# A graph layer's messages: three bf16 pieces or one fp32 word for the sums by node

## What was changed

A message is kept as one fp32 word. `MSG_REST` goes, with its six semaphore hand-overs a block; the selection matrix is fp32; the window sum is an fp32 matmul of 64 columns in each of the four column tiles, for each of the four sets; `ADD` reads the sum straight from PSUM, with no reduction of three pieces before it. `PRE` gets a wait of its own for the messages of the block before, whose input it overwrites.

```diff
-        msg = [sb(f"msg{i}", [P, J, PIECES, F]) for i in range(2)]
-        msg_top = [m[:, :, :, :].bitcast(BF16)[:, :, :, 1::2] for m in msg]
-        sel = [sb(f"sel{i}", [P, J, Q], BF16) for i in range(2)]
-        sel_x = sb("sel_x", [P, J, Q], BF16)
+        msg = [sb(f"msg{i}", [P, J, F]) for i in range(2)]
+        sel = [sb(f"sel{i}", [P, J, Q]) for i in range(2)]
+        sel_x = sb("sel_x", [P, J, Q])
...
-        psA = [t[:, 0:PIECES * FQ].rearrange("p (c f) -> p c f", c=PIECES) for t in psT[1:3]]
+        psA = [t[:, 0:FQ] for t in psT[1:3]]
...
                 for j in range(sets):
                     for t in range(P // Q):
-                        last = nc.tensor.matmul(psA[par][t * Q:(t + 1) * Q, :, :], s[:, j, :],
-                                                msg_top[par][:, j, :, t * FQ:(t + 1) * FQ],
+                        last = nc.tensor.matmul(psA[par][t * Q:(t + 1) * Q, :], s[:, j, :],
+                                                msg[par][:, j, t * FQ:(t + 1) * FQ],
                                                 start=(j == 0), stop=(j == sets - 1), tile_position=(0, t * Q))
...
             def AGG(b, par, before=None, sets=J):
-                pe.wait_ge(mlo_done, 2 * b + 2)
+                pe.wait_ge(msg_done, 2 * b + 2)
...
-            def MSG_HI(b, par):
+            def MSG(b, par):
                 for q in range(2):
                     act.wait_ge(pre_done, 2 * b + q + 1)
-                    nc.scalar.activation(msg[par][:, 2 * q:2 * q + 2, 0, :], pre[q][:, :, :], ACT.Relu
-                                         ).then_inc(mhi_done, 1)
+                    nc.scalar.activation(msg[par][:, 2 * q:2 * q + 2, :], pre[q][:, :, :], ACT.Relu
+                                         ).then_inc(msg_done, 1)
...
             def PRE(b, half, par, of=psM, halves=range(2)):
                 for q in halves:
+                    if type(b) is not int or b > 0:
+                        dve.wait_ge(msg_done, 2 * b - 1 + q)
                     dve.wait_ge(m2_done, 4 * b + 2 * q + 2)
...
-            def MSG_REST(b, par, first_set=0, sets=J):
-                n = 2 if first_set + sets > J // 2 or b == BLOCKS - 1 else 1
-                by = 2 if sets == J or b == BLOCKS - 1 else 1
-                dve.wait_ge(mhi_done, 2 * b + n)
-                m, top = msg[par], msg_top[par]
-                s = slice(first_set, first_set + sets)
-                for c, done in ((0, mmid_done), (1, mlo_done)):
-                    if c == 1:
-                        dve.wait_ge(mmid_done, 2 * b + n)
-                    nc.vector.tensor_tensor(m[:, s, c + 1, :], m[:, s, c, :], top[:, s, c, :],
-                                            ALU.subtract).then_inc(done, by)
...
-            def sum_pieces(par):
-                return nc.vector.tensor_reduce(summed[par][:, :], psA[par][:, :, :].rearrange("p c f -> p f c"),
-                                               AX.X, ALU.add)
             def ADD(b, par, w, first=False, own=0):
...
                 dve.wait_ge(agg_done, b + 1)
-                sum_pieces(par).then_inc(sum_done, 1)
-                dve.wait_ge(sum_done, b + 1)
...
-                    last = nc.vector.scalar_tensor_tensor(window(w), summed[par][:, :], mask[:, bass.ds(b, 1)], window(w),
+                    last = nc.vector.scalar_tensor_tensor(window(w), psA[par], mask[:, bass.ds(b, 1)], window(w),
                                                           ALU.mult, ALU.add)
```

More of the change, by code:

```diff
@@ L44 @@
 I32 = mybir.dt.int32
-BF16 = mybir.dt.bfloat16
 P = 128
@@ L66 @@
 FQ = F // (P // Q)
-PIECES = 3
 TAILN = NODES - (WIN - 1) * P
@@ L128, in gnn_program @@
         part_q = sb("part_q", [P, 1])
-        summed = [sb(f"summed{i}", [P, FQ]) for i in range(2)]
         ident = sb("ident", [P, P])
@@ L226, in gnn_program @@
         pre_done = sem("pre_done")
-        mhi_done = sem("mhi_done")
-        mmid_done = sem("mmid_done")
-        mlo_done = sem("mlo_done")
+        msg_done = sem("msg_done")
         sel_done = sem("sel_done")
         agg_done = sem("agg_done")
-        sum_done = sem("sum_done")
-        sumx_done = sem("sumx_done")
         added = sem("added")
@@ L674, in _ @@
             HIDDEN(2, 0, "e")
-            MSG_HI(0, 0)
-            MSG_HI(1, 1)
+            MSG(0, 0)
+            MSG(1, 1)
             for b in (3, 4):
@@ L683, in _ @@
                     act.wait_ge(agg_done, 1)
-                MSG_HI(b - 1, (b - 1) % 2)
+                MSG(b - 1, (b - 1) % 2)
             with act.Fori(1, PAIRS) as i:
@@ L689, in _ @@
                     HIDDEN(b, 1 - u, "e")
-                    MSG_HI(b - 1, u)
+                    MSG(b - 1, u)
             b = BLOCKS - 2
@@ L701, in _ @@
             w_hi(WN2_IN, 1, e_in[1], KH, w2["n"][0])
-            MSG_HI(b, 0)
+            MSG(b, 0)
             act.wait_ge(pre_done, 2 * BLOCKS)
-            nc.scalar.activation(msg[1][:, 0:JL, 0, :], pre[0][:, 0:JL, :], ACT.Relu).then_inc(mhi_done, 2)
+            nc.scalar.activation(msg[1][:, 0:JL, :], pre[0][:, 0:JL, :], ACT.Relu).then_inc(msg_done, 2)
             act.wait_ge(m1_done, 4 * BLOCKS - 4)
@@ L854, in ADDX @@
                         dve.wait_ge(aggx_done, before + k)
-                        sum_pieces(par).then_inc(sumx_done, 1)
-                        dve.wait_ge(sumx_done, before + k)
                         w = window_at(w_first, k)
-                        nc.vector.tensor_tensor(window(w), summed[par][:, :], window(w), ALU.add).then_inc(addedx, 1)
+                        nc.vector.tensor_tensor(window(w), psA[par], window(w), ALU.add).then_inc(addedx, 1)
                         with dve.If(more > k):
@@ L997, in two @@
                 w_1 = windows(b - 2)
-                MSG_REST(b - 1, 0)
                 E_LO(b + 2, 1)
@@ L1010, in two @@
                     TR(b + 3, i + 3, 0)
-                MSG_REST(b, 1)
             HID_LO(2, 0)
@@ L1016, in _ @@
             PRE(0, 0, 0)
-            MSG_REST(0, 0)
             PRE(1, 0, 1, of=psM_early)
             TR(4, 2, 0)
-            MSG_REST(1, 1)
             two(0, first=True)
@@ L1037, in _ @@
             w_0 = windows(b - 1)
-            MSG_REST(b - 1, 0, 0, 2)
             w_1 = windows(b)
             PRE(b - 1, b // 2, 0, halves=(1,))
-            dve.wait_ge(mhi_done, 2 * b - 1)
+            dve.wait_ge(msg_done, 2 * b - 1)
             dve.wait_ge(m2_done, J * b + J)
@@ L1046, in _ @@
                                     ).then_inc(pre_done, 2)
-            MSG_REST(b - 1, 0, 2, 2)
-            MSG_REST(b, 1, 0, JL)
             ADD(b - 1, 0, w_0)
```

## The computation

```python
h = relu(layernorm(x))                               # x: 2500 x 256
e = relu(edge @ We1 + be1) @ We2 + be2               # edge: 82500 x 256, hidden 512
msg = relu(h[src] + e)                               # 82500 messages of 256
agg = segment_sum(msg, dst, num_segments=2500)       # dst is sorted
out = x + relu(((1 + eps) * h + agg) @ Wn1 + bn1) @ Wn2 + bn2
```

## Baseline

| | before |
|---|---|
| time, median of 3 runs | 2016.33 us (2016.32 to 2017.16) |
| profiled execution, time | 2017.26 us |
| profiled execution, span | 2015.4 us |
| TensorE busy | 1970.8 us (98%) |
| VectorE busy | 1615.7 us (80%) |
| ScalarE busy | 1168.0 us (58%) |
| GpSimd busy | 831.5 us (41%) |
| VectorE, splitting the messages (L787), 326 instructions | 395.9 us |

### One profiled run, no edit

One profiled execution on the slowest core, in us unless ns is written; L12 is line 12 of the kernel. 1 busy time (PEld: TensorE's weight loads), 2 busy tenths in 40 slices (PEclk: granted clock), 3 DMA queues, 4 the chain that ended last, 5 costly groups with the idle time before them and its releaser, 6 DMA issues.

```text
span 2015.4 us, 46066 instructions
## 1 busy us (share of the span) xinstructions
PE 1970.8 (98%) x14584; PEld 1747.8 (87%) x14585; DVE 1615.7 (80%) x2400; ACT 1168.0 (58%) x1855; POOL 831.5 (41%) x829
## 2 busy tenths in 40 slices
PE   5999999999999999999999999999999999999979
PEld 4888888888888888888888888888888888888868
DVE  7878888887888788788878878887888788888875
ACT  4656655665565566556556655655565566556544
POOL 3534434443444444444444444443444444344420
PEclk9999999999999999999999999999999999999989
DMA  7655554444454444444444444444444444444322
GB/s 178 126 100 101 108 98 83 90 95 86 84 96 91 83 86 97 88 83 96 92 83 85 96 89 83 93 92 86 83 96 92 83 92 93 86 83 93 76 67 82
DMA packets 396740, 186.07 MB, mean 92 GB/s; under 512 B 363684, under 2 KB 375024, under 8 KB 396722
## 3 DMA queue, kind: packets, MB, share of 16 engines
q1 hardware_dynamic: 362434, 98.50, 27.3%
q0 software_dynamic: 31104, 84.98, 18.9%
q10 hardware_dynamic: 3184, 2.36, 0.5%
HBM read 177.95 MB, written 5.19 MB: 91 GB/s over the span
## 4 chain that ended last, share of the span: by engine, by line
PE 95%; DVE 2%; ACT 1%; DMA 1%; issue 0%; DVEq 0%; SPq 0%; ACTq 0%; POOL 0%; POOLq 0%
PE psM L462 16%; PE psM L463 15%; PE psM L464 15%; PE psH L447 11%; PE psH L449 11%; PE psH L448 11%; PE psT L447 4%; PE psT L449 4%; PE psT L448 4%; PE psT_sums L477 2%; PE psT L477 1%; DVE msg L787 0%; ACT xh L635 0%; DMA e_in<-in_edge_attr_dram 0%; DVE stats L892 0%
## 5 line engine op out<-in xcount | busy, mean ns | idle before, releaser
L386 POOL DMA_INDIRECT hg<-h_rows,idx_now x648 | 781.0, 1205 | 293.9 <-issue 157.3
L462 PE MATMUL psM<-w2e_hi,hid_hi 128*128 128x256 f32 x2564 | 728.2, 284 | 0.0
L463 PE MATMUL psM<-w2e_lo,hid_hi 128*128 128x256 f32 x2564 | 719.7, 281 | 0.0
L464 PE MATMUL psM<-w2e_hi,hid_lo 128*128 128x256 f32 x2564 | 719.6, 281 | 0.0
L629 ACT ACTIVATE msg<-pre 128x512 f32<-128x512 f32 x322 | 203.6, 633 | 677.3 <-DVE pre L774 677.3
L462 PEld LDWEIGHTS psM<-w2e_hi,hid_hi 128*128 128x128 f32 x2564 | 483.9, 189 | 16.8 <-issue 13.2
L463 PEld LDWEIGHTS psM<-w2e_lo,hid_hi 128*128 128x128 f32 x2564 | 483.8, 189 | 3.3
L464 PEld LDWEIGHTS psM<-w2e_hi,hid_lo 128*128 128x128 f32 x2564 | 483.8, 189 | 0.0
L787 DVE TENSOR_TENSOR msg<-msg 128x1024 f32<-128x1024 f32 (+1 forms) x326 | 395.9, 1215 | 23.0 <-ACT msg L629 5.0
L774 DVE TENSOR_TENSOR pre<-psM,hg 128x512 f32<-128x512 f32 x320 | 220.4, 689 | 232.6 <-PE psM L464 232.0
L447 PE MATMUL psH<-eT_hi,w1e_hi 128*128 128x512 f32 x972 | 386.7, 398 | 15.9 <-DVE eT_lo L750 12.4
(11 more groups left out here) (143 smaller groups left out, 2002.5 us busy)
## 6 DMA issues: line engine op xcount, KB each, us to landing
e_in<-in_edge_attr_dram SPq DMA_DIRECT2D x644, 128.0 KB
hg<-h_rows,idx_now POOLq DMA_INDIRECT x648
h_rows<-h_sb SPq DMA_DIRECT2D x5, 512.0 KB, 3.3
h_sb<-xh SPq DMA_DIRECT2D x16, 160.0 KB, 5.1
out_dram<-pre SPq DMA_DIRECT2D x9, 256.0 KB, 2.1
xh<-in_x_dram SPq DMA_DIRECT2D x4, 512.0 KB, 6.9
hg<-in_x_dram SPq DMA_DIRECT2D x4, 512.0 KB, 4.3
hg<-in_L_gnn_We_dram ACTq DMA_DIRECT2D x4, 128.0 KB, 3.6
```

Source lines behind the costliest of these rows:

```text
L386: pool.indirect_dma_start(out=hg[par][:, j, :], out_offset=None, in_=htab, in_offset=bass.IndirectOffsetOnAxis(ap=idx_now[par][:, j:j + 1] ...
L462: nc.tensor.matmul(ps, hid_hi[par][:, k, c], hi[:, k, :], start=(k == 0), stop=False)
L463: nc.tensor.matmul(ps, hid_hi[par][:, k, c], lo[:, k, :], start=False, stop=False)
L464: last = nc.tensor.matmul(ps, hid_lo[par][:, k, c], hi[:, k, :], start=False, stop=(k == KH - 1))
```

## Forecast, written ahead of the run

TensorE was taken to bound the loop over edge blocks, so only the window sums' TensorE time counted there. 2016 us + 19 us in the loop - 7 us in the tail = 2028 us, range 2006 to 2120 us.

## Measured

New time over old: 1.005, so close to no change.

| | before | after |
|---|---|---|
| time, median of 5 runs | 2016.33 us (2016.18 to 2017.33) | 2026.71 us (2024.88 to 2029.10) |
| ratio after/before, 95% interval | | 1.005 (1.0039 to 1.0061) |
| profiled span | 2015.4 us | 2027.2 us |
| TensorE busy | 1970.8 us | 1990.5 us |
| VectorE busy | 1615.7 us | 1213.9 us |

What follows compares the result with a forecast made beforehand.

Steps and rivals of the forecast that it cites:

- VectorE's work buys nothing in the loop: Loop over edge blocks: TensorE, busy 899.60 of 900 us, sets the time, so removing VectorE work there gains nothing.
- Four tiles side by side, an fp32 column four times: Window sums: four column tiles stream together; fp32 makes all four products, 0.47 us a window instead of 0.35.
- The loop term, +19 us: Loop over edge blocks: fp32 window sums add 0.12 us for each of 162 blocks, 19 us.
- The tail, -7 us: Before the last sums: start about 5 us earlier without subtractions, two reductions go (1 us), shorter pause perhaps 1 us.
- The feared case: Window sums: fp32 breaks the tiles' overlap, 1.87 us a window, +1.5 us x 162, about 2250 us; slower overall 0.80.
- the two-pass case: Window sums: fp32 costs only two products, 0.23 us a window, -19 us loop, -7 us tail, 1990 us; faster 0.14.

## Looking back

### Why the prediction was right

The kernel became slower because the window sums take more time of TensorE, which has none to spare. With the bf16 matmuls of 192 columns put back into the changed kernel (the upper half of each message word read three times, so its lower bits are left out) and all else left as changed it took 2005.2 us, so the fp32 sums alone cost 21.5 us, and everything else in the change gains 11.8 us against the kernel before. The other half of the test, the kernel before with only its sums made fp32, took 2036.5 us, 19.4 us more. From these two runs alone, 19.4 - 11.8 = 7.6 us would be expected; the measured 10.4 us is within 3 us of it, and the traces show the difference in the tail.

- **VectorE's work buys nothing in the loop: right.** VectorE's busy time fell from 730 to 539 us in 900 us of the loop, and without the split the period of two blocks did not fall: it is 23.55 us in the kernel before and 23.55 us in the changed kernel with bf16 sums. TensorE was busy for 899.6 us of the 900 before.
- **Four tiles side by side, an fp32 column four times: right.** The prediction put a window's sum at 0.35 us before and 0.47 us after. The windows start 0.36 and 0.48 us apart. Sums of bf16 operands with 256 columns, four times the 64, and half as many matmul records were nearly as long, 0.47 us apart and 2022.5 us in all. Sums of fp32 with 128 columns were 0.90 us apart (2090.4 us, one run). The Trainium skill (FP8 and Floating Point Precision, TensorE Precision Notes) names four passes for true fp32; these two runs agree, with 0.41 ns for each column time. The Trainium skill (TensorE: Matmul & The Clock Gate, Part 3: Packing small matmuls) lets matmuls of different tiles overlap; the 0.48 us for 16 fp32 matmuls agrees, since one after another they would take 1.7 us (16 x 256 x 0.41 ns).
- **The loop term, +19 us: right, slightly small.** The period of two blocks grew from 23.55 to 23.82 us, which makes 21 us over 81 pairs; the whole kernel lost 19.4 us by the fp32 sums without the rest of the change and 21.5 us with it. Columns are 17 us of it (192 to 256 bf16 columns: 2005.2 to 2022.5 us).
- **The tail, -7 us: the cause was right.** The prediction added 5 us for the sums that start earlier, 1 us for the two reductions and 1 us for the shorter pause. The splits between the last blocks kept TensorE idle for 7.76 us before the last sums; the changed kernel idles 2.73 us, and the stretch from the last pair of sums to the end of the kernel is 5.4 us shorter: 4.6 us up to the last sums, 0.5 us from there to the node network and 0.3 us behind. In the changed kernel with bf16 sums it is 8.2 us shorter (6.2, 1.0 and 1.0). The changed kernel comes short of that partly because ScalarE, now the one waited for, casts node weights ahead of the message, and because its last sums ran at a granted clock of 0.50.
- **Missing: the start.** The prediction looked at the steady loop and the tail alone. At the start VectorE is behind, and TensorE stood 2.16 us for the split of the third block; the clock granted after it averaged 0.72 for 6 us, by estimate another 1.7 us. Without the split the pause is gone and the clock is 1.00 in that stretch, which gains 4 us with the loop's loss taken out. In the kernel before with only fp32 sums the pause (1.69 us) and the 0.72 are both still there. Over the whole start the gain is 3.3 us, and only the pause is a clear part of it: the changed kernel had the low clock earlier instead (0.75 from 50 to 60 us), and the mean of the first 100 us is 0.95 in both.

So the sum came out right, 12 us forecast against 10.4. That it is so close is partly luck, since two errors lie against each other: the gains are 11.8 us instead of 7 (the start was missing), the sums cost up to 21.5 us instead of 19. The feared case, fp32 matmuls that no longer overlap (2250 us), did not come, nor did the two-pass case (1990 us).

### What to carry to other kernels

Where TensorE is full, cost a change of operand type in column times a tile: here each bf16 piece cost one column time and the fp32 word four, so the three pieces took a quarter less time a window (0.36 against 0.48 us), and in the loop the splitting cost nothing, since VectorE had time to spare. Count this way only near the widths measured: with a third of the bf16 columns or half the fp32 ones the sums shrank by less than their columns. Read the start and the tail apart from the loop: work on an engine that costs nothing in the steady state can cost there, by the wait and perhaps by a lower clock after it; compare the granted clock over the whole start before counting that as a gain. When two parts of a change pull in opposite directions, put each part alone into a kernel; here a loss of 10 us was a loss of about 20 and a gain of about 12, which add up to within 3 us.

### What the hardware showed

- An fp32 matmul written once stands twice in the record, 219 ns each with 64 columns where a bf16 matmul of 64 columns in the same tiles takes 193 ns. The 26 ns more are 64 columns at 0.41 ns, so each record takes two column times for a column, and the two together four.
- Narrow matmuls in column tiles shrank by less than their columns. In the loop, windows of 16 matmuls of 64 bf16 columns started 0.34 us apart and the pair took 0.60 us, where columns alone would give 0.11 us a window; with 32 fp32 columns, 32 records a window, it was 0.42 to 0.46 us apart and 0.85 us a pair (columns: 0.21 us a window). Halving the fp32 columns so gave 18 us of the 38 us that columns promised (2026.7 to 2008.7 us).
- Part of this belongs to the loop and not to the matmuls: the first pair, ahead of the loop, had its windows 0.24 us apart with 64 bf16 columns, 15 ns a matmul, and 0.33 us apart with 32 fp32 columns (82.56 and 82.89), while the full fp32 windows were 0.47 us apart there and 0.48 in the loop. What adds 0.1 us between narrow windows in the loop was not tried.
